# A transformer block with routed experts: the shared expert's third batch moves from behind the experts into the crossing ahead of them

## The edit

`EARLY` goes from 2 to 3: batch 2 of the shared expert (the third) is computed in the crossing. Its first hidden product comes behind the last rank product, then follow batch 1's down product and its second hidden product; its own down product stands in the first quad of the experts, between `c_gu` and the next transposes. The rest follows from that: banks and buffers are dealt anew, the second down product shares its banks with the first one's and waits for that one's addition, `x2T` loads 3 and 4 are issued during the first quads, 5 at the end of the quads, 6 and 7 among the loads of the experts' outputs, and VectorE's additions of the experts' outputs are grouped behind other batches. It is the whole diff that follows.

```diff
--- before.py
+++ after.py
@@ -51,7 +51,7 @@
     REGION = T + P
     TILES = T * K // P + E
     QUADS = TILES // 4
-    EARLY = 2
+    EARLY = 3
     ORDER = [5, 6, 7, 0, 1, 2, 3, 4]
     FRONT = E // 4
     REST = TILES - E
@@ -171,10 +171,10 @@
 
         def dxT_of(b):
 
-            return [x2T_b, x2T_a, x2T_c, x2T_b, x2T_d, x2T_c, x2T_b, x2T_d][b]
+            return [x2T_b, x2T_a, x2T_c, x2T_b, x2T_c, x2T_d, x2T_b, x2T_c][b]
 
         def dh_of(b):
-            return dh_early if b == 1 else dh_even if b in (2, 4, 6) else [dh_hi, dh_lo]
+            return dh_early if b == 1 else dh_even if b in (3, 5, 7) else [dh_hi, dh_lo]
 
         def silu_of(b):
             return dh_second if b == 1 else dh
@@ -314,7 +314,7 @@
         def hidden_banks(b, f):
 
             if b < EARLY:
-                at = [2, 4, 6, 2][FK * b + f]
+                at = [2, 4, 6, 2, 0, 4][FK * b + f]
                 return bank[at:at + 2]
             at = (FK * (b - EARLY) + f) % 3
             return bank[2 * at:2 * at + 2]
@@ -435,6 +435,9 @@
             sp.wait_ge(S["xn2_ready"], B)
             sp.wait_ge(S["xn2_half"], 1)
             load_weights_hi((B - 1) * NT * D, B * NT * D)
+            sp.wait_ge(S["we_l"], B - 1)
+            sp.wait_ge(S["we_hi_out"], 16 * (B - 1))
+            load_residual(2)
 
             def load_quad(q, par):
 
@@ -468,11 +471,8 @@
             sp.wait_ge(S["ddn"], 2 * EARLY)
             load_x2T(3)
             load_quad(5, 1)
-
-            sp.wait_ge(S["we_l"], B - 1)
-            sp.wait_ge(S["we_hi_out"], 16 * (B - 1))
-            load_residual(2)
             load_residual(3)
+            load_x2T(4)
             load_quad(6, 0)
             load_residual(4)
             load_residual(5)
@@ -483,12 +483,10 @@
 
 
             sp.wait_ge(S["cgu"], 2 * QUADS)
-            load_x2T(4)
+            load_x2T(5)
             sp.wait_ge(S["cdn"], 2 * QUADS)
             load_residual(6)
             load_residual(7)
-            sp.wait_ge(S["dgu"], FK * 3)
-            load_x2T(5)
 
             def load_y(b):
                 for k, rows in enumerate([y_second, y_best]):
@@ -496,7 +494,7 @@
                         .then_inc(S[f"y_in{b}"], 16)
 
             def store_final(b):
-                sp.wait_ge(S["y_added"], B if b == B - 2 else b + 1)
+                sp.wait_ge(S["y_added"], b + 1)
                 if b >= EARLY:
                     sp.wait_ge(S["dsum"], b + 1)
                 sp.dma_start(out_v[ORDER[b]], res[b].rearrange("p j d -> p (j d)")).then_inc(S["out_done"], 16)
@@ -515,10 +513,12 @@
                 load_y(b)
             sp.wait_ge(S["dgu"], FK * 4)
             load_x2T(6)
-            for b in range(B // 2, B):
-                load_y(b)
+            load_y(B // 2)
+            load_y(B // 2 + 1)
             sp.wait_ge(S["dgu"], FK * 5)
             load_x2T(7)
+            load_y(B // 2 + 2)
+            load_y(B // 2 + 3)
             for b in range(B - 1):
                 store_final(b)
             store_last_half(0)
@@ -795,6 +795,8 @@
 
                 if b > EARLY:
                     act.wait_ge(S["dhm"], FK * b - FK + f + 1)
+                elif b == 2:
+                    act.wait_ge(S["dhl"], FK)
                 a.activation(silu_of(b)[:, f, :], hidden_banks(b, f)[0][:, :], ACT.Silu).then_inc(S["dsi"], 1)
 
             def d_h(b):
@@ -816,6 +818,9 @@
             d_silu(1, 1)
             d_h(1)
             gate_exp(B - 1)
+            d_silu(2, 0)
+            d_silu(2, 1)
+            d_h(2)
 
             def c_x(q):
                 for h in range(2):
@@ -856,6 +861,7 @@
             c_x(0)
             act.wait_ge(S["row_end"], 1)
             pad_tails(act, mybir.EngineType.Activation, E - 4)
+            act.wait_ge(S["dhl"], FK * EARLY)
             quads(act, c_step, 4)
             d_silu(EARLY, 0)
             c_y(QUADS - 1, (QUADS - 1) % 4, 3)
@@ -1223,11 +1229,15 @@
                 elif isinstance(q, int) and q == 1:
                     map_read()
 
+            add_early(0)
+            d_mul(2, 0)
             map_counts()
+            d_mul(2, 1)
+            d_h(2)
             c_x(0)
             c_gate(0, 0)
-            add_early(0)
             add_early(1)
+            add_early(2)
             quads(dve, c_step, 4)
 
             def add_experts(b):
@@ -1241,7 +1251,7 @@
                     .then_inc(S["y_added"], 1)
 
 
-            behind = {4: [0, 1], 5: [2, 3], 6: [4, 5, 7], 7: [6]}
+            behind = {5: [0, 1], 6: [2, 3], 7: [4, 5, 6, 7]}
             for b in range(EARLY, B):
                 d_mul(b, 0)
                 d_mul(b, 1)
@@ -1254,7 +1264,7 @@
 
 
             last_res = res[B - 1].rearrange("p j d -> p (j d)")
-            dve.wait_ge(S["y_added"], B - 1)
+            dve.wait_ge(S["y_added"], B)
             for m in range(2):
                 dve.wait_ge(S["ddn"], 2 * (B - 1) + m + 1)
                 cols = slice(m * NT * D // 2, (m + 1) * NT * D // 2)
@@ -1441,6 +1451,8 @@
                         pe.wait_ge(S["x1_done"], B)
                     elif b == 1:
                         pe.wait_ge(S["dhm"], 1)
+                    elif b == 2 and f == 1:
+                        pe.wait_ge(S["logit_read"], B)
                     elif FK * (b - EARLY) + f >= 3:
                         pe.wait_ge(S["dhl"], FK * b + f - 2)
                 for c in parts:
@@ -1456,7 +1468,7 @@
                 pe.wait_ge(S["dhl"], FK * (b + 1))
                 if b == 0:
                     pe.wait_ge(S["dhm"], 3)
-                elif EARLY < b < B - 1:
+                elif b == 1 or EARLY < b < B - 1:
                     pe.wait_ge(S["dsum"], b)
                 for n in range(NT):
                     if n in between:
@@ -1494,6 +1506,9 @@
             logits(B - 1, at=5)
             d_dn(0)
             rank(B - 1, at=2)
+            d_gu(2, 0)
+            d_dn(1)
+            d_gu(2, 1)
 
             def c_t(q, par):
                 pe.wait_ge(S[f"cx_in{par}"], 32 * (q - par) + 64)
@@ -1546,6 +1561,8 @@
             def c_step(q, m, first=False, last=False):
                 tiles = 3 if last else 4
                 c_gu(q, tiles)
+                if first:
+                    d_dn(EARLY - 1)
                 if not last:
                     c_t(q + 1, (m + 1) % 2)
                 if not first:
@@ -1556,8 +1573,8 @@
                 if isinstance(q, int) and q == 1:
                     map_rows()
 
+            pe.wait_ge(S["dhm"], FK * 2 + 1)
             c_t(0, 0)
-            d_dn(1)
             pe.wait_ge(S["rank_read"], B)
             pe.wait_ge(S["we_hi_in"], 64)
             pe.wait_ge(S["we_l"], B - 1)
```

## What the kernel has to compute

```python
def _L0_attn_ref(x, Wq, Wk, Wv):
    q = jnp.einsum('bne,de->bnd', x, Wq)
    k = jnp.einsum('bne,de->bnd', x, Wk)
    v = jnp.einsum('bne,de->bnd', x, Wv)
    logits = jnp.einsum('bnd,bmd->bnm', q, k)
    score = jax.nn.softmax(logits, axis=-1) * NORM_FACT
    return jnp.einsum('bnm,bmv->bnv', score, v)

def _L0_ffn_ref(x, Wr, Wg, Wu, Wd, Sg, Su, Sd):
    xf = x.reshape(T, d)
    shared = jax.nn.silu(xf @ Sg) * (xf @ Su) @ Sd
    probs = jax.nn.softmax(xf @ Wr, axis=-1)
    topk_p, topk_i = jax.lax.top_k(probs, K)
    cw = jnp.zeros((T, n_exp)).at[jnp.arange(T)[:, None], topk_i].add(topk_p)
    # for each expert e: routed += silu(xf @ Wg[e]) * (xf @ Wu[e]) @ Wd[e] * cw[:, e:e+1]
    return (routed + shared).reshape(b, s, d)

x = x + _L0_attn_ref(_layernorm(x), Wq, Wk, Wv)
x = x + _L0_ffn_ref(_layernorm(x), Wr, Wg, Wu, Wd, Sg, Su, Sd)
```

## Where the time went without the edit

| | before |
|---|---|
| time, median of 3 | 390.24 us |
| profiled execution: its time / its span | 388.26 us / 386.5 us |
| TensorE matmul busy | 370.4 us (96%) |
| VectorE / ScalarE / GpSimd busy | 269.1 / 224.4 / 221.7 us |
| DMA moved | 86.89 MB, mean 225 GB/s |
| 195 to 205 us: TensorE busy | 9.69 of 10.00 us |
| 205 to 215 us: TensorE busy | 7.88 of 10.00 us |
| 255 to 300 us (experts): TensorE busy | 44.96 of 45.00 us |
| 350 to 360 us: DMA | 413 GB/s |
| 360 to 370 us: TensorE busy / DMA | 7.51 of 10.00 us / 414 GB/s |
| 370 to 386.5 us: TensorE busy / granted clock | 12.72 of 16.50 us / 0.90 |

### One profiled run, no edit

How to read it: one execution, slowest core, us unless ns; L and a number is a source line. 1 busy time by engine, 2 the same in 40 slices (tenths; PEclk the granted TensorE clock), 3 DMA queues, 4 the chain that set the end, 5 groups by cost and what they waited for, 6 DMA issues and landing times.

```text
span 386.5 us, 8758 instructions
## 1 busy us (share of the span) xinstructions
PE 370.4 (96%) x2688; PEld 338.4 (88%) x2689; DVE 269.1 (70%) x770; ACT 224.4 (58%) x466; POOL 221.7 (57%) x253
## 2 busy tenths in 40 slices
PE   8899999999999999998997998999999999999976
PEld 7789898898989888896877888999999999888865
DVE  4777687978888697786769945555556554349965
ACT  3774957659393856828253565766676676432301
POOL 3102415776676676646676657567666767637820
PEclk9999999999999999999999999999999999999989
DMA  8997981633607173846573979965665563779972
GB/s 258 386 301 224 311 337 58 236 121 122 235 28 273 54 273 120 348 187 227 174 243 135 265 238 335 347 181 150 187 181 160 190 177 142 268 276 414 412 314 109
DMA packets 46062, 86.89 MB, mean 225 GB/s; under 512 B 6601, under 2 KB 32846, under 8 KB 44496
## 3 DMA queue, kind: packets, MB, share of 16 engines
q1 hardware_dynamic: 37776, 68.28, 52.0%
q0 software_dynamic: 6864, 16.93, 11.9%
q10 hardware_dynamic: 1392, 1.32, 1.2%
HBM read 46.06 MB, written 42.40 MB: 229 GB/s over the span
## 4 chain that ended last, share of the span: by engine, by line
PE 72%; DMA 11%; DVE 5%; SPq 4%; issue 3%; ACT 2%; POOL 2%; POOLq 0%; DVEq 0%; ACTq 0%
PE bank L1277 57%; DMA x2T_d<-x2T_dram 5%; PE bank L1505 4%; PE bank L1284 3%; PE bank L1394 3%; DMA cx<-rows_by_expert 3%; SPq L495 2%; DMA y_by_token<-cy,dest 2%; POOL y_by_token L641 2%; PE bank L1531 1%; SPq L445 1%; ACT cy L845 1%; PE bank L1324 1%; DMA x<-in_L_attn_x 1%; PE bank L1326 1%
## 5 line engine op out<-in xcount | busy, mean ns | idle before, releaser
L641 POOL DMA_INDIRECT y_by_token<-cy,dest x79 | 77.9, 986 | 37.9 <-ACT cy L845 19.1
L597 POOL DMA_INDIRECT rows_by_expert<-xn,slot x64 | 62.8, 981 | 23.5 <-issue 20.4
L674 ACT ACTIVATE xn<-x,shift,rstd 128x256 f32 (+1 forms) x58 | 30.2, 591 | 38.6 <-POOL shift L580 38.6
L1277 PE MATMUL bank<-we_hi,cxT_hi 128*128 (+1 forms) x158 | 46.2, 292 | 0.4 <-DVE cxT_lo L879 0.4
L1277 PE MATMUL bank<-we_hi,cxT_lo 128*128 (+1 forms) x158 | 44.5, 281 | 0.0
L1277 PE MATMUL bank<-we_lo,cxT_hi 128*128 (+1 forms) x158 | 44.3, 280 | 0.0
L1277 PE MATMUL bank<-v_hi,pT_hi 128*128 128x256 f32 x128 | 36.9, 288 | 0.0
L1277 PE MATMUL bank<-v_lo,pT_hi 128*128 128x256 f32 x128 | 36.2, 283 | 0.0
L1277 PE MATMUL bank<-v_hi,pT_lo 128*128 128x256 f32 x128 | 36.1, 282 | 0.0
L572 POOL TENSOR_SCALAR var_eps<-mean_var 128x4 f32<-128x4 f32 x14 | 3.2, 229 | 53.0 <-DVE mean_var L901 52.7
L879 DVE TENSOR_TENSOR chT_lo<-bank,chT_hi 128x512 fp32r<-128x512 f32 (+1 forms) x20 | 13.7, 684 | 28.1 <-ACT chT_hi L658 28.1
(11 more groups left out here) (243 smaller groups left out, 1203.8 us busy)
## 6 DMA issues: line engine op xcount, KB each, us to landing
cx<-rows_by_expert SPq DMA_DIRECT2D x80, 130.0 KB
y<-y_by_token SPq DMA_DIRECT2D x16, 512.0 KB, 10.6
we_hi_dram<-we_hi_part SPq DMA_DIRECT2D x7, 768.0 KB, 4.2
x_dram<-x SPq DMA_DIRECT2D x8, 512.0 KB, 2.8
x<-in_L_attn_x SPq DMA_DIRECT2D x7, 512.0 KB, 7.7
x2T_dram<-x2T_a SPq DMA_DIRECT2D x3, 1024.0 KB
we_hi<-we_hi_dram SPq DMA_DIRECT2D x1, 3072.0 KB, 10.7
rows_by_expert<-pads SPq DMA_DIRECT2D x1, 2080.0 KB
```

Of the source, the lines that this page charges most:

```text
L597: g.indirect_dma_start(rows_by_expert, bass.IndirectOffsetOnAxis(ap=slot[par][:, c:c + 1], axis=0), xn2[par][:, c % NT, :], None).then_inc ...
L641: g.indirect_dma_start(y_by_token, bass.IndirectOffsetOnAxis(ap=dest[m][:, s:s + 1], axis=0), cy[m % 2][:, s, :], None, bounds_check=2 * T ...
L674: last = a.activation(dst[:, j, 0:D], src, ACT.Identity, bias=shift[k][:, j:j + 1], scale=rstd[k][:, j:j + 1])
L1277: last = t_.matmul(dst, l, r, start=(n == 0), stop=(n == 3 * len(terms) - 1))
```

## Expected

The matrix engine was taken to bound the kernel nearly everywhere, 370.4 of 386.5 us busy. 10.5 us lost, 5.5 won back and 3.7 for additions gave 8.7 us slower: 399.0 us, range 393.5 to 403.0.

## Measured

Run time went up by 2.7%.

The kernel after took 400.4 us (median of 4 runs, 397.65 to 401.14) against 389.76 us before (387.52 to 390.37): a ratio of 1.0271 with a 95% interval of 1.0206 to 1.0336. The medians are 10.6 us apart; the two profiled executions, 401.14 and 388.26 us, are 12.9 us apart, and so are their spans: the profiled execution after is the longest of its four, the one before is among the shorter ones. The ratios are taken over the fast executions alone and can differ a little from the quotient of two medians.

The account below looks back on a forecast made before the run.

Parts of the forecast that it names:

- 10.5 us lost in the crossing: From the crossing to the last scatter: experts start and end about 10.5 us later, and with them the last scatter.
- 5.5 us won in the tail: Behind the last scatter: removed products and the old 2.49 us wait, less late column fetches, give 5.5 us back.
- 3.7 us lost by additions at the end: Behind the last but one down product: four expert additions instead of one; three more cost about 3.7 us.
- 8.4 us of products: One batch's two hidden products, 5.60 us, and down product, 2.84 us, go from the tail into the crossing.
- 2.3 us of wait ahead of the first expert product: In the crossing: no product left between first transposes and first expert product to cover conversions; new wait, about 2.3 us.
- 0.6 us for an addition: In the crossing: the second down product needs the first one's addition; new wait, about 0.6 us.
- 0.8 us of row waits won: Ahead of the experts' end: 0.8 us of row waits may vanish, taken off the lag.
- the one-hot wait: In the crossing: the 2.07 us wait for one-hot rows stays, as the rank product still stands ahead of the third batch.
- the 2.49 us wait for batch 7's columns: In the tail: the old 2.49 us wait goes, along with 8.4 us of products.
- come 4.9 us late: In the tail: batch 6's columns, fetched only behind the last scatter, come 4.9 us late with one batch fewer ahead.
- 0.5 us was allowed: In the tail: batch 7's columns come perhaps 0.5 us late.

## Review

### Why the prediction held, and which of its terms did not

The forecast was 399.0 us, slower, from 10.5 us lost in the crossing, 5.5 us won in the tail and 3.7 us lost by additions at the end. The measured 400.4 us lies in its range of 393.5 to 403.0, but the first term was too small: in the profiled pair the sum is 15.8 - 6.1 + 3.2 = 12.9 us. That the total held owes something to luck: the range of 9.5 us was wide enough for a first term 5.3 us off, and the medians are 10.6 us apart where the profiled pair is 12.9.

**Main cause.** Most of the loss comes not from the place of the third batch but from two orders that came with the change. First, the second batch's down product was moved away from between the first transposes and the first expert product, where it had covered conversions on ScalarE and VectorE; put back there alone, the kernel had a ratio of 1.0138 to the kernel before instead of 1.0271, 5.2 us better, and in the profiled execution everything from the first expert product on stood about 6 us earlier. Second, batch 6's columns (batches count from 0, so the third is batch 2) are fetched only behind the last scatter, and with one batch less ahead of them they come too late; fetched as soon as their buffer was free, the kernel was 3.1 us better (1.0191, an interval that overlaps the other's), and the 4.24 us wait was gone from its trace. With both, and a third edit that alone brought nothing (batch 4's columns fetched later), the third batch still in the crossing, the kernel took 389.0 us against 388.79, a ratio of 1.0043 (0.9985 to 1.0101): some 1.7 us of the 10.6 are left, and the interval holds anything from nothing to 3.9.

**The crossing: the term that was mis-sized.** The forecast was that the experts end 10.5 us later: 8.4 us of products, 2.3 us of wait ahead of the first expert product, 0.6 us for an addition, 0.8 us of row waits won. In the profiled pair the 19th quad's down products came 15.8 us later (324.52 to 340.33); in two further executions with the same crossing, one with batch 6's columns fetched early and one with batch 4's fetched late, 15.1 and 13.7 us. The products were right (8.4 us) and so nearly was the wait (2.69 us). Left out was the slow clock behind waits. Behind the 2.69 us wait TensorE's granted clock was 0.50 over 222 to 224 us, and the first quad's products took 4.23 us (221.68 to 225.91) instead of about 2.9: 1.3 us. Behind the 2.04 us wait for the one-hot rows it was 0.63 over 208 to 212 us, and the third batch's first hidden product took 4.18 us instead of 2.8: 1.4 us, which are of this execution rather than of the change, as the kernel before had the same wait and kept 1.00.

The row waits did not vanish either: 0.42 + 2.77 us against 0.25 + 0.65 + 1.35 us before, 0.9 us more instead of 0.8 less, with a clock of 0.57 over 262 to 266 us behind the longer one. With batch 4's columns fetched later the seventh quad waited no longer and the sixth 2.18 us, and the ratio was 1.0304. They also vary without the change: the sixth quad waited 1.35 us in the profiled execution of the kernel before, and 4.66 and 3.09 us in two kernels that differ from it only behind that place. The 0.6 us for the addition did not show in the profiled execution of the change, where the slow clock covered it; in the two further executions of the same crossing that wait was 2.38 us, and the one-hot wait, which was forecast to stay, was absent.

The Trainium skill, on the page "TensorE: Matmul & The Clock Gate", section "What's actually happening", says that the throttled state is the default and that activity releases it, with an effective clock of 1.2 or 2.4 GHz. The trace agrees: behind the 4.24 us wait the granted clock was 0.50 over 370 to 373 us, and 1.00 over 376 to 378 us.

**The tail: right, by the mechanism named.** The forecast was that 8.4 us of products and the 2.49 us wait for batch 7's columns leave, and that batch 6's columns, which the kernel before had 3.5 us before they were needed, come 4.9 us late. They came 4.24 us late, at 370.1, issued at 357.46 with 12.6 us to land. Batch 7's columns, for which 0.5 us was allowed, were not waited for at all. The slow clock was left out here too, but it stood behind the old wait as well: the hidden products behind it took 7.82 us after and 7.22 us before, where 5.6 us is full speed, 0.6 us more. Of the lag of 15.8 us at the 19th quad, 9.7 us were left at the last but one down product (376.64 to 386.35), 6.1 us won (8.4 + 2.49 - 4.24 - 0.6 = 6.05). That taking a batch out of the old tail is worth little was shown apart: with five sixths of the third batch's products (7.0 us) left out there, the kernel before gained 1.6 us (0.9958, interval 0.9908 to 1.0009); it waited longer, 5.08 us, for batch 7's columns.

**The additions at the end: nearly right.** Three more additions of experts' outputs behind the last but one down product were put at 3.7 us; four of them took 4.7 us where one took 1.22, and the lag grew from 9.7 us there to 12.9 us at the end, 3.2 us. That was read from the trace and not tried by itself.

**What stands ahead of the last scatter is not paid in full.** The forecast carried all of the crossing's lag to the last scatter, and the experiments began from the theory that such time is paid in full at the end. The third batch's 8.4 us of products, done once more among the experts of the kernel before, cost 6.0 us (1.0153; 4.3 to 7.6): the wait for batch 7's columns fell from 2.49 to 1.33 us and the slow clock behind it went, 1.6 us. Less the 1.6 us above, products moved across the scatter cost about 4.4 us by themselves under the old order of loads, with intervals that leave about 2 to 7. With batch 6's columns fetched early, in the kernel with all three edits, the stretch from the outputs' first load to the end was 39.5 us instead of the 46.7 us of the kernel before, and of the whole loss about 1.7 us were left.

Open: whether the kernel before would gain from an earlier fetch too (not tried), so that the third batch's place is judged only against the kernel before as it stands; what the rows' waits among the sixth and seventh quads come from; and how the 8.9 us between the kernel after and the one with all three edits are shared, as the row waits of the latter were shorter too (1.41 us in all).

Of the 16.1 us of TensorE's idle time before, which the forecast placed in the crossing and at the very end, 4.7 us lie ahead of the crossing; no term of the sum uses them.

### What to carry to other kernels

When work is moved into a gap, look at what the work that already stands there covers: a product that hid a chain of conversions is worth its place, and putting it back gained 5.2 us here. When work is taken out of a stretch, list the loads that the work had hidden and the event each is issued behind; a load that had 3.5 us to spare is late as soon as more than that is removed ahead of it. Count a wait on TensorE with the slow clock that may follow it: where the clock fell, 1.3 to 2.2 us here on top of waits of 2.0 to 4.2 us. And before a mark of one execution is put down to an edit, look at the same mark in other executions with the same code ahead of it: the rows' wait of one quad was 1.35, 3.09 and 4.66 us.

### What the runs showed of the hardware

**The clock did not fall behind every wait.** Behind a 2.07 us wait for the one-hot rows the kernel before kept a granted clock of 1.00 over 208 to 212 us; behind the same wait of 2.04 us the kernel after had 0.63, and behind 2.07 us the one with all three edits 0.67. Waits of 1.89 and 1.61 us for batch 7's columns, in the kernel after with batch 6's columns fetched early and in that with all three edits, left it at 1.00 (375 to 379 and 368 to 372 us). A wait of 2.38 us at the same place of the same crossing was followed by 0.57 over 211 to 215 us in the kernel with batch 6's columns fetched early and by 1.00 over the same stretch in the one with batch 4's fetched late. So the length of the wait alone did not decide.

**One VectorE instruction took 2.5 us or 0.29 us.** The one-hot comparison is 292 ns in the median of its eight instances in the kernel before, and 2554 ns in the last, which runs beside a GpSimd subtraction. In four of the eight profiled executions the last one took 2.5 us, in the other four 0.29 us. VectorE, then GpSimd, in the kernel after:

```profile
205.09 2.53 DVE L978 TENSOR_TENSOR onehot<-expert_no,top_no 128x128 bf16<-128x128 f32 x1
207.76 1.28 DVE L885 TENSOR_TENSOR dh_lo_early<-dh_second,dh_hi_early 128x512 fp32r<-128x512 f32 x2
```

```profile
205.65 1.82 POOL L605 TENSOR_TENSOR we_lo<-we_raw,we_hi 128x768 fp32r<-128x768 f32 x1
```

And in the kernel with batch 6's columns fetched early, whose crossing is the same:

```profile
205.29 0.29 DVE L978 TENSOR_TENSOR onehot<-expert_no,top_no 128x128 bf16<-128x128 f32 x1
205.74 3.14 DVE L885 TENSOR_TENSOR dh_lo_early<-dh_second,dh_hi_early 128x512 fp32r<-128x512 f32 x2
```

```profile
206.47 1.85 POOL L605 TENSOR_TENSOR we_lo<-we_raw,we_hi 128x768 fp32r<-128x768 f32 x1
```

GpSimd came 0.8 us later there, the comparison went through in 0.29 us, and the pair of subtractions behind it took 3.14 us instead of 1.28. Either way about 1.9 to 2.2 us are lost, only at another instruction: on the path in the first case (TensorE's 2.04 us wait), and in the second one too, through the addition that batch 1's down product waited for (2.38 us). With that down product behind the first transposes the second case cost TensorE no wait, and the first expert product started at 215.73; with the same crossing and a comparison of 2.56 us it started at 219.10.

The Trainium skill, on the page "SBUF — State Buffer", section "SBUF: two separate sides", says that VectorE and GpSimd share one pair of ports as an exclusive lock, which a VectorE operation with two SBUF inputs contends for with a GpSimd operation that reads SBUF: whichever starts first has it for its whole instruction, and the other one blocks. The trace agrees as to the blocking: the comparison, which has two such inputs, ended at 207.62, 0.15 us behind GpSimd's end at 207.47. Its rows do not show the order: the comparison's starts at 205.09, 0.56 us ahead of GpSimd's at 205.65, and still it is the one that was held up. Why is not shown.
